# A new order for the calls of a decoder layer's loop body, on four compute queues

## The chip, the cores and the metric

One core of one Trainium2 chip runs the whole program: TensorE (PE in the profile, its weight loads PEld), VectorE (DVE), ScalarE (ACT), GpSimd (POOL), and SyncE (SP), whose queue issues all DMAs. Each engine runs its own queue in program order and waits at semaphores. The metric is the device time of one execution in microseconds; lower is better.

## The reference

Three sublayers, each followed by a layernorm, on x of shape [32, 256, 512] and a context of the same shape:

```python
# 1: minLSTM in log space, per channel, along the 256 positions
f, i, h = x @ W_f.T + b_f, x @ W_i.T + b_i, x @ W_h.T + b_h
diff  = softplus(-f) - softplus(-i)
log_f, log_i = -softplus(diff), -softplus(-diff)
log_h = cumsum(log_f) + cumlogsumexp(log_i + log_g(h) - cumsum(log_f))
x = layernorm(x + exp(log_h))
# 2: mLSTM-style attention, 8 heads of 64, x the queries, the context keys and values
ig, fg = gates(concat(x, ctx, ctx))
log_D = tril(cumsum(logsigmoid(fg))_s - cumsum(logsigmoid(fg))_t + ig_t);  m = max_t(log_D)
C = (q k^T / 8) * exp(log_D - m)
out = C / (max(|sum_t C|, exp(-m)) + 1e-6) @ v
x = layernorm(x + layernorm_per_head(out) * norm_w)
# 3: linear layer with a low-rank addition to its weight
x = layernorm(x @ (W + up_aux @ lora_up @ lora_down @ down_aux).T + b)
```

## The kernel before, in words

The 32 sequences go in 16 pairs of two; a pair is 512 tokens, four tiles of 128. A turn of the loop body, `step(q)`, holds three stages of three different pairs, so that each engine has work from all: stage a of pair q+1 (the recurrence), stage b of pair q (attention), stage f of pair q-1 (the linear layer), and the beginning of stage a of pair q+2 (the first of its four channel blocks). Turns 0, 1, 14 and 15 are written out, 2 to 13 are a loop; turn 0 has no stage f, turn 14 starts no pair 16, turn 15 has no stage a.

Each engine has its own `step(q)`, which is a list of calls written out by hand; the order of that list is the order of the queue. What an engine waits for stands inside the called helper.

- **Stage a.** For channel block c (0 to 3) and gate n (0 f, 1 i, 2 h), `a_product(q, c, n, part)` issues three fp16 matmuls per part (high and low halves, L557 to L559), 4 parts to a product, into one of three PSUM banks. ScalarE: `a_exp`, `a_soft` (an exp and a ln pass), `a_exp_diff`, `a_forget`. VectorE: `a_cap` (L1377, a minimum on `soft`), `a_cap_diff` (L1381, the same on `fgate`), `a_gate` (L1395, L1398; frees the bank), `a_scan` (L1408 `neg_in`, then two scans L1413 into `hid`). GpSimd: `a_diff` (L1858). Then `a_turn_hidden` turns `hid`, `a_norm`, `a_mean`, `a_rstd`, `a_shift`, `a_apply` make x1.
- **Stage b.** `b_turn_ctx`, `b_turn_x1` turn context and x1; ScalarE (`b_split_hi`) and VectorE (`b_split_lo`, L1441) split the result into fp16 halves. `b_gates_ctx`, `b_gates_x1` (L611, waits for the last two lo splits), `b_turn_gates`, `b_pre`, `b_decays`, `b_cumulate`, `b_a`, `b_rows`, `b_max`, `b_max_back`, `b_gap` make the decays and their maximum. Per pair of heads: `b_spread_max`, `b_decay` (ScalarE), `b_mask` (GpSimd, L1869), `b_scores` (L668), `b_weights` (L1504), `b_values` (L692 to L694). Then `b_take_out`, `b_head_moments`, `b_head_stats`, `b_head_rstd`, `b_head_norm` (L1549, L1555, L1557, writes `hn`) and, on GpSimd, `b_add` (L1885, L1892).
- **Stage f.** `stats2_of`, `rstd2_of`, `shift2_of` (L1573, two columns), `apply2`, `f_turn_x2`, `f_split_x2`, `f_last` (product with the folded weight; bias in its first matmul), `f_take`, `f_out_stats`, `f_rstd3`, `f_shift3` (L1613, four columns), `f_out`. In turn 0 `prep_last` prepares that weight instead (identity and low-rank part in the same bank).

Turned tiles and scores share two PSUM banks X[0] and X[1], dealt alternately to the uses in the order of `X_ORDER`; a turn or a scores call waits until the use two before has been read (`x_free`, set by VectorE's lo split, `b_weights` or `a_norm`). VectorE stands thus between one use of a bank and the next. `b_add(q-1, 1)` on GpSimd starts when `b_head_norm(q-1, 1)` ends, `b_add(q, 0)` when `b_head_norm(q, 0)` ends, `a_diff(q, c)` when gates and scan c-1 are done.

Of the kernel before, what the change touches and what calls it, by code (L numbers as in the profile page):

```python
# [52 lines left out]
class Steps:  # L53
# [54 lines left out]
def bass_decoder_postln(nc, x, ctx_in, W_f, b_f, W_i, b_i, W_h, b_h, igate_w, igate_b, fgate_w,  # L108
# [7 lines left out]
    with ExitStack() as stack:  # L116
# [278 lines left out]
        def _(sp):  # L395
# [21 lines left out]
            def step(q):  # L417
# [4 lines left out]
                if a:  # L422
                    sp.wait_ge(att_full, q * GROUPS + GROUPS // 2)
                    load_ctx(q + 1, 0)
# [42 lines left out]
        def _(pe):  # L467
# [271 lines left out]
            def step(q):  # L739
                a, turn, f = stages(q)  # L740
                xb = x_step(q)
                if a:
                    a_products(q + 1, 1, 0, xb)
                    a_product(q + 1, 1, 1, 0, xb)
                    a_product(q + 1, 1, 1, 1, xb)
                    a_product(q + 1, 1, 1, 2, xb)
                b_turn_ctx(q, 0, xb)
                if a:
                    a_product(q + 1, 1, 1, 3, xb)
                b_turn_ctx(q, 1, xb)  # L750
                if a:
                    a_product(q + 1, 1, 2, 0, xb)
                b_turn_ctx(q, 2, xb)
                if a:
                    a_product(q + 1, 1, 2, 1, xb)
                b_turn_ctx(q, 3, xb)
                if a:
                    a_product(q + 1, 1, 2, 2, xb)
                b_turn_x1(q, 0, xb)
                if a:  # L760
                    a_product(q + 1, 1, 2, 3, xb)
                    a_product(q + 1, 2, 0, 0, xb)
                b_turn_x1(q, 1, xb)
                if a:
                    a_product(q + 1, 2, 0, 1, xb)
                    a_product(q + 1, 2, 0, 2, xb)
                    a_product(q + 1, 2, 0, 3, xb)
                b_turn_x1(q, 2, xb)
                b_turn_x1(q, 3, xb)
                b_gates_ctx(q, xb)  # L770
                b_gates_x1(q, xb)
                if a:
                    a_product(q + 1, 2, 1, 0, xb)
                    a_product(q + 1, 2, 1, 1, xb)
                b_turn_gates(q)
                if a:
                    a_product(q + 1, 2, 1, 2, xb)
                    a_product(q + 1, 2, 1, 3, xb)
                    a_product(q + 1, 3, 0, 0, xb)
                b_cumulate(q)  # L780
                if a:
                    a_product(q + 1, 3, 0, 1, xb)
                    a_product(q + 1, 2, 2, 0, xb)
                b_rows(q)
                if a:
                    a_product(q + 1, 2, 2, 1, xb)
# [4 lines left out]
                if a:  # L791
                    a_product(q + 1, 3, 0, 2, xb)
# [4 lines left out]
                if a:  # L797
                    a_product(q + 1, 2, 2, 2, xb)
                    a_product(q + 1, 2, 2, 3, xb)
                b_max_back(q)  # L800
# [4 lines left out]
                if a:  # L805
                    a_product(q + 1, 3, 0, 3, xb)
                if f:
                    f_turn_x2(q - 1, 3, xb)
                else:
                    prep_last(3)  # L810
                b_spread_max(q, 0, 0)
                if a:
                    a_product(q + 1, 3, 1, 0, xb)
                b_scores(q, 0, 0, xb)
                if a:
                    a_product(q + 1, 3, 1, 1, xb)
# [5 lines left out]
                if a:  # L822
                    a_product(q + 1, 3, 1, 2, xb)
                    a_product(q + 1, 3, 1, 3, xb)
                if f:
                    f_last(q - 1, 0, 2, xb)
                b_spread_max(q, 0, 2)
                if f:
                    f_last(q - 1, 0, 3, xb)
                b_scores(q, 0, 1, xb)  # L830
                if f:
                    f_last(q - 1, 1, 0, xb)
                b_spread_max(q, 0, 3)
                if f:
                    f_last(q - 1, 1, 1, xb)
                    f_last(q - 1, 1, 2, xb)
                if a:
                    a_product(q + 1, 3, 2, 0, xb)
                if f:
                    f_last(q - 1, 1, 3, xb)  # L840
                if a:
                    a_product(q + 1, 3, 2, 1, xb)
                b_scores(q, 0, 2, xb)
                if a:
                    a_product(q + 1, 3, 2, 2, xb)
                    a_product(q + 1, 3, 2, 3, xb)
                b_values(q, 0, 0, xb)
                if turn:
                    a_turn_x(q + 2, 0, xb)
                b_values(q, 0, 1, xb)  # L850
                if turn:
                    a_turn_x(q + 2, 1, xb)
                b_values(q, 0, 2, xb)
                b_values(q, 0, 3, xb)
                b_scores(q, 0, 3, xb)
                b_values(q, 0, 4, xb)
                if turn:
                    a_turn_x(q + 2, 2, xb)
                b_values(q, 0, 5, xb)
                b_values(q, 0, 6, xb)  # L860
                if turn:
                    a_turn_x(q + 2, 3, xb)
                b_values(q, 0, 7, xb)
                b_scores(q, 1, 0, xb)
                b_spread_max(q, 1, 0)
                if turn:
                    a_product(q + 2, 0, 0, 0, xb)
                    a_product(q + 2, 0, 0, 1, xb)
                if f:
                    f_last(q - 1, 2, 0, xb)  # L870
                if turn:
                    a_product(q + 2, 0, 0, 2, xb)
                if f:
                    f_last(q - 1, 2, 1, xb)
                b_spread_max(q, 1, 1)
# [4 lines left out]
                b_scores(q, 1, 1, xb)  # L880
                if turn:
                    a_product(q + 2, 0, 0, 3, xb)
                if f:
                    f_last(q - 1, 3, 1, xb)
                if a:
                    a_turn_hidden(q + 1, 0, xb)
                if f:
# [4 lines left out]
                b_scores(q, 1, 2, xb)  # L892
                b_spread_max(q, 1, 3)
                if turn:
                    a_product(q + 2, 0, 1, 0, xb)
                if turn:
                    a_product(q + 2, 0, 1, 1, xb)
                b_values(q, 1, 0, xb)
                if turn:
                    a_product(q + 2, 0, 1, 2, xb)  # L900
                b_values(q, 1, 1, xb)
# [3 lines left out]
                if turn:  # L905
                    a_product(q + 2, 0, 1, 3, xb)
                    a_product(q + 2, 0, 2, 0, xb)
                    a_product(q + 2, 0, 2, 1, xb)
                b_values(q, 1, 2, xb)
                if a:  # L910
                    a_turn_hidden(q + 1, 3, xb)
                b_values(q, 1, 3, xb)
                if turn:
                    a_product(q + 2, 0, 2, 2, xb)
                if turn:
                    a_product(q + 2, 0, 2, 3, xb)
                b_scores(q, 1, 3, xb)
                b_values(q, 1, 4, xb)
# [42 lines left out]
        def _(act):  # L961
# [175 lines left out]
            def step(q):  # L1137
# [833 lines left out]
```

## Time and profile before

| what | value |
|---|---|
| median of 3 runs | 1569.17 us (1565.95 to 1571.63) |
| profiled execution | 1572.65 us, span 1570.9 us |
| mean granted TensorE clock | 0.876 of full speed |
| instructions | 25942 |
| TensorE, VectorE, ScalarE, GpSimd busy | 86%, 73%, 67%, 24% of the span |

Times in the profile count from the first instruction of the span. Busy time of TensorE includes matmuls at the lower clock, so a busy TensorE isn't a fast one; the granted clock (1.00 is 2.4 GHz, 0.50 is 1.2 GHz) is read beside it. A name in a row like `fgate<-splus` is output and input of an instruction; `[4.16 <-DVE x1T_lo L1441]` at its end is how long the engine sat idle before it, and which instruction ended that.

### The profile page before, as it was taken

To read this page: it belongs to the slowest core of one execution; us is meant where nothing else is said; L and a number is where in the kernel's file an instruction comes from. 1 tells how busy PE (TensorE), PEld (TensorE's weight loads), DVE (VectorE), ACT (ScalarE), POOL (GpSimd) and SP (SyncE) were. 2 spreads that over 40 slices of the span, in tenths; PEclk is the share of its full clock that TensorE was granted. 3 is DMA by queue.
4 is the path that set the end of the run, shared out by engine and by line. 5 is a ranking of instruction groups with operands and counts; after the bars stand their busy time and mean duration, and the time that the engine had idled before them with its cause. 6 is when DMAs were issued, how large, how long until landed. Compare 5 with 4: busy or idle time off the path is not lost.

```text
span 1570.9 us, 25942 instructions
## 1 busy us (share of the span) xinstructions
PE 1354.2 (86%) x8400; PEld 833.9 (53%) x8400; DVE 1147.6 (73%) x2865; ACT 1045.6 (67%) x2201; POOL 379.9 (24%) x434
## 2 busy tenths in 40 slices
PE   5888989898898989889898888989888898988585
PEld 3345546455554645556465555646455564655462
DVE  3655877778787777877777787777778777778655
ACT  3765675767677576767767676776767667676444
POOL 2122232123123212312321231222223222222211
PEclk7998988889898888989888898888889888889587
DMA  7010201212030121103011120301111020010101
GB/s 230 3 54 1 81 1 41 68 41 67 0 107 0 40 67 40 67 0 105 2 40 67 40 67 0 102 5 40 67 40 67 0 89 18 13 68 14 41 1 54
DMA packets 65506, 72.52 MB, mean 46 GB/s; under 512 B 5828, under 2 KB 38596, under 8 KB 65467
## 3 DMA queue, kind: packets, MB, share of 16 engines
q1 hardware_dynamic: 65466, 72.03, 14.0%
q8 instruction: 21, 0.34, 0.1%
q14 instruction: 19, 0.15, 0.0%
HBM read 55.24 MB, written 16.78 MB: 46 GB/s over the span
## 4 chain that ended last, share of the span: by engine, by line
PE 51%; DVE 18%; ACT 14%; issue 11%; DMA 2%; SPq 1%; POOL 1%; DVEq 0%; ACTq 0%; POOLq 0%
PE bank L557 7%; PE bank L558 7%; PE bank L559 7%; DVE neg_in L1408 3%; PE bank L694 3%; PE bank L693 3%; PE bank L692 3%; ACT soft L990 3%; DVE x1T_lo L1441 2%; ACT soft L988 2%; ACT dec L1050 2%; DVE xT_lo L1372 2%; PE bank L545 2%; DVE hid L1413 2%; PE bank L733 2%
## 5 line engine op out<-in xcount | busy, mean ns | idle before, releaser
L557 PE MATMUL bank<-xT_hi,w_hi 128*128 128x512 f16 x768 | 318.3, 414 | 3.9 <-DVE splus L1398 2.9
L558 PE MATMUL bank<-xT_lo,w_hi 128*128 128x512 f16 x768 | 318.4, 415 | 0.0
L559 PE MATMUL bank<-xT_hi,w_lo 128*128 128x512 f16 x768 | 317.4, 413 | 0.0
L1869 POOL TENSOR_SCALAR_AFFINE_SELECT dec<-dec 128x256 f32<-128x256 f32 x256 | 114.0, 471 | 453.1 <-ACT dec L1050 453.1
L1858 POOL TENSOR_TENSOR fgate<-splus 128x512 f32<-128x512 f32 x64 | 85.7, 1339 | 479.9 <-DVE hid L1413 271.1
L1504 DVE SCALAR_TENSOR_TENSOR wts<-bank,dec 128x384 f32<-128x384 f32 x256 | 137.1, 548 | 70.0 <-PE bank L673 47.9
L1048 ACT ACTIVATE dec<-bank,a_tok 128x256 f32<-128x256 f32 x256 | 121.3, 474 | 72.9 <-PE bank L657 72.9
L990 ACT ACTIVATE soft<-soft 128x512 f32<-128x512 f32 x192 | 119.3, 628 | 73.7 <-DVE soft L1377 69.6
L1398 DVE SCALAR_TENSOR_TENSOR splus<-bank,bias_in,soft 128x512 f32<-128x512 f32 x128 | 95.5, 746 | 60.2 <-ACT soft L990 60.1
L559 PEld LDWEIGHTS bank<-xT_hi,w_lo 128*128 128x128 f16 x768 | 80.7, 105 | 107.6 <-issue 29.5
L557 PEld LDWEIGHTS bank<-xT_hi,w_hi 128*128 128x128 f16 x768 | 85.5, 111 | 87.6 <-issue 19.7
L1885 POOL TENSOR_TENSOR hn<-hn,normw_bc 128x1024 f32<-128x1024 f32 x31 | 73.4, 2367 | 219.8 <-DVE hn L1557 219.8
L668 PE MATMUL bank<-x1T_hi,ctxT_hi 64*128 64x256 f16 (+1 forms) x512 | 70.1, 262 | 63.6 <-DVE xT_lo L1372 34.3
L558 PEld LDWEIGHTS bank<-xT_lo,w_hi 128*128 128x128 f16 x768 | 79.7, 104 | 60.3 <-issue 16.7
L694 PE MATMUL bank<-ctx_v,wts 128*128 128x65 f32 x512 | 110.8, 302 | 0.0
L693 PE MATMUL bank<-ctx_v,wts 128*128 128x65 f32 x512 | 110.6, 301 | 0.0
L692 PE MATMUL bank<-ctx_v,wts 128*128 128x65 f32 x512 | 104.0, 289 | 1.8 <-ACT att L1061 1.4
L692 PEld LDWEIGHTS bank<-ctx_v,wts 128*128 128x128 f32 x512 | 93.3, 217 | 14.6 <-ACT att L1061 2.0
L733 PE MATMUL bank<-w_hi,x2T_hi 128*128 128x512 f16 x256 | 99.0, 387 | 0.0
L734 PE MATMUL bank<-w_lo,x2T_hi 128*128 128x512 f16 x256 | 98.1, 383 | 0.0
L735 PE MATMUL bank<-w_hi,x2T_lo 128*128 128x512 f16 x256 | 98.1, 383 | 0.0
L1413 DVE TENSOR_TENSOR_SCAN hid<-fgate,neg_in 128x256 f32<-128x256 f32 x128 | 95.6, 788 | 2.2
(185 smaller groups left out, 3092.9 us busy)
## 6 DMA issues: line engine op xcount, KB each, us to landing
x_in<-in_x_dram SPq DMA_DIRECT2D x16, 1024.0 KB, 6.9
x_res<-in_x_dram SPq DMA_DIRECT2D x16, 1024.0 KB, 6.4
ctx_v<-in_ctx_dram SPq DMA_DIRECT2D x64, 256.0 KB, 3.3
out_dram<-y SPq DMA_DIRECT2D x15, 1024.0 KB, 6.0
x<-in_L_attn_W_f_dram SPq DMA_DIRECT2D x1, 1024.0 KB, 5.7
y<-in_L_attn_W_i_dram SPq DMA_DIRECT2D x1, 1024.0 KB, 10.1
hid<-in_L_attn_W_h_dram SPq DMA_DIRECT2D x1, 1024.0 KB, 12.6
y<-in_L_ffn_W_dram SPq DMA_DIRECT2D x1, 1024.0 KB, 8.4
```

The source lines that it names most:

```text
L557: pe.matmul(to[:, :], hi, xT_hi[:, part, :], start=(part == 0), stop=False)
L558: pe.matmul(to[:, :], hi, xT_lo[:, part, :], start=False, stop=False)
L559: mm = pe.matmul(to[:, :], lo, xT_hi[:, part, :], start=False, stop=(part == CH - 1))
L692: pe.matmul(Z[0][:, col], wts[:, h, 0:P], ctx_v[:, 2 * b, h // 2, own], start=True, stop=True)
L693: pe.matmul(Z[1][:, col], wts[:, h, P:SEQ], ctx_v[:, 2 * b, h // 2, own], start=True, stop=False)
L694: mm = pe.matmul(Z[1][:, col], wts[:, h, SEQ:KQ], ctx_v[:, 2 * b + 1, h // 2, own], start=False, stop=True)
L733: pe.matmul(to[:, :], hi, w_hi[:, 3, part, :], start=False, stop=False)
L990: nc.scalar.activation(to, to, ACT.Ln, bias=1.0).then_inc(ln_ready, 1)
L1048: nc.scalar.activation(dec[:, h, 0:SEQ], Y[:, n * SEQ:(n + 1) * SEQ], ACT.Exp, bias=a_tok[:, 0, row:row + 1])
L1413: V.tensor_tensor_scan(hid[:, c, at], f[:, at], neg_in[:, at], 0.0, ALU.mult, ALU.subtract)\
L1504: V.scalar_tensor_tensor(out=wts[:, h, :], in0=src[:, 0:KQ], scalar=QK_SCALE, in1=dec[:, h, :], op0=ALU.mult, op1=ALU.mult).then_inc(free, 1)
L1869: last = G.affine_select(out=diag, in_=diag, compare_op=ALU.is_ge, fill=0.0, base=0, pattern=[[0, 2], [1, P]], channel_multiplier=-1)
```

## The change

The calls of `step(q)` are put in another order, on TensorE, ScalarE, VectorE and GpSimd; each call keeps its arguments and its conditions. The list `X_ORDER` is broken into other lines and has the same entries in the same order; the SyncE queue joins two conditions into one. Nothing is added or taken away; identity and bias in the last product are in both kernels. The core of the diff (the loop body of TensorE first, then ScalarE, VectorE, GpSimd):

```diff
@@ TensorE
                     a_products(q + 1, 1, 0, xb)
+                    a_product(q + 1, 1, 2, 0, xb)
                     a_product(q + 1, 1, 1, 0, xb)
                     a_product(q + 1, 1, 1, 1, xb)
+                b_turn_ctx(q, 0, xb)
+                b_turn_ctx(q, 1, xb)
                     a_product(q + 1, 1, 1, 2, xb)
+                    a_product(q + 1, 1, 2, 1, xb)
+                b_turn_ctx(q, 2, xb)
+                b_turn_ctx(q, 3, xb)
...
                 b_turn_x1(q, 0, xb)
+                b_turn_x1(q, 1, xb)
+                b_gates_ctx(q, xb)
                     a_product(q + 1, 2, 0, 0, xb)
...
                 b_turn_x1(q, 2, xb)
                 b_turn_x1(q, 3, xb)
-                b_gates_ctx(q, xb)
-                b_gates_x1(q, xb)
                     a_product(q + 1, 2, 1, 0, xb)
                     a_product(q + 1, 2, 1, 1, xb)
+                    a_product(q + 1, 2, 1, 2, xb)
+                b_gates_x1(q, xb)
...
+                    a_turn_x(q + 2, 0, xb)
+                b_spread_max(q, 1, 0)
                     a_product(q + 1, 3, 2, 3, xb)
+                    a_turn_x(q + 2, 1, xb)
                 b_values(q, 0, 0, xb)
                 b_values(q, 0, 1, xb)
                 b_values(q, 0, 2, xb)
                 b_values(q, 0, 3, xb)
+                    a_product(q + 2, 0, 0, 0, xb)
                 b_scores(q, 0, 3, xb)
...
@@ ScalarE
+                    a_exp_diff(q + 1, 0)
+                    a_exp(q + 1, 1, 0)
                     rstd2_of(q - 1, 0, steps_f)
                 b_split_hi(q, 0, xb, "ctxT")
+                b_split_hi(q, 1, xb, "ctxT")
+                    a_soft(q + 1, 1, 0)
                 b_split_hi(q, 2, xb, "ctxT")
                 b_split_hi(q, 3, xb, "ctxT")
+                    b_head_rstd(q - 1, 1, steps_f)
...
@@ VectorE
                 b_split_lo(q, 0, xb, "ctxT")
                 b_split_lo(q, 1, xb, "ctxT")
+                    a_cap_diff(q + 1, 0)
+                    a_gate(q + 1, 1, 0)
                 b_split_lo(q, 2, xb, "ctxT")
-                    a_gate(q + 1, 1, 0)
                 b_split_lo(q, 3, xb, "ctxT")
                     b_head_norm(q - 1, 1, steps_f)
+                    a_cap(q + 1, 1)
                 b_split_lo(q, 0, xb, "x1T")
                 b_split_lo(q, 1, xb, "x1T")
-                    a_cap_diff(q + 1, 0)
-                    a_cap(q + 1, 1)
+                    a_gate(q + 1, 1, 1)
                 b_split_lo(q, 2, xb, "x1T")
+                b_split_lo(q, 3, xb, "x1T")
                     shift2_of(q - 1, 0)
-                b_split_lo(q, 3, xb, "x1T")
...
                 b_weights(q, 0, 5, xb)
+                    a_scan(q + 1, 1, steps_a)
                     f_out_stats(q - 1, 0, steps_f)
+                    a_gate(q + 1, 3, 1)
+                    a_split_x(q + 2, 0, xb)
+                    a_cap(q + 1, 3)
+                    a_split_x(q + 2, 1, xb)
                     f_out_stats(q - 1, 1, steps_f)
...
-                    a_scan(q + 1, 2, steps_a)
-                    a_split_x(q + 2, 0, xb)
-                    a_split_x(q + 2, 1, xb)
...
+                    a_scan(q + 1, 2, steps_a)
+                b_weights(q, 1, 0, xb)
+                b_weights(q, 1, 1, xb)
...
+                b_head_norm(q, 0, steps_b)
                 b_weights(q, 1, 4, xb)
+                    f_shift3(q - 1)
                 b_weights(q, 1, 5, xb)
-                b_head_norm(q, 0, steps_b)
-                    f_shift3(q - 1)
...
+                    a_gate(q + 2, 0, 2)
                     a_gate(q + 2, 0, 1)
-                    a_gate(q + 2, 0, 2)
@@ GpSimd
                     a_diff(q + 1, 1)
+                b_mask(q, 0, 0)
                     a_diff(q + 1, 2)
-                b_mask(q, 0, 0)
...
+                b_mask(q, 1, 0)
                     a_diff(q + 1, 3)
-                b_mask(q, 1, 0)
```

## Rows read from the trace of the kernel before

**Rows 1.** The page: busy us, share of the span, instructions of each engine.

```profile
PE 1354.2 (86%) x8400; PEld 833.9 (53%) x8400; DVE 1147.6 (73%) x2865; ACT 1045.6 (67%) x2201; POOL 379.9 (24%) x434
```

**Rows 2.** Windows: length, busy PE, PEld, DVE, ACT, POOL (count), clock, DMA, GB/s.

```profile
844.04:936.43 92.39, 82.31 (x518) 50.93 (x518) 70.74 (x178) 64.37 (x136) 22.92 (x26) 0.89 0.14 45
...
848.00:857.00 9.00, 9.00 (x35) 4.39 (x31) 4.05 (x12) 5.48 (x12) 1.28 (x1) 0.52 0.00 0
...
887.00:898.00 11.00, 10.67 (x54) 8.07 (x54) 7.84 (x36) 5.82 (x14) 0.77 (x2) 0.53 0.30 88
902.00:936.40 34.40, 32.70 (x230) 20.54 (x228) 29.22 (x77) 27.01 (x56) 10.51 (x11) 1.00 0.23 76
...
111.30:206.10 94.80, 80.36 (x501) 50.15 (x500) 68.22 (x168) 57.56 (x122) 23.99 (x25) 0.87 0.11 34
...
1404.70:1489.00 84.30, 64.27 (x412) 42.59 (x412) 61.38 (x164) 49.63 (x110) 20.55 (x23) 0.78 0.08 26
```

**Rows 3.** Waits of TensorE: us in total, times, longest us.

```profile
PE bank L611 <- DVE x1T_lo L1441: 61.6, 16, 4.2
PE bank L668 <- DVE xT_lo L1372: 34.3, 28, 2.2
```

**Rows 4.** Timeline of TensorE, 921 to 926: start us, us, engine, line, operation.

```profile
921.00 0.38 PE L557 MATMUL bank<-xT_hi,w_hi 128*128 128x512 f16 x1
921.22 0.38 PE L558 MATMUL bank<-xT_lo,w_hi 128*128 128x512 f16 x1
...
925.05 0.65 PE L582 MATMUL bank<-ident,ctx_v 128*128 128x128 f32 x4 [0.65 <-DMA ctx_v<-in_ctx_dram]
```

**Rows 5.** Timeline of VectorE and GpSimd around the x1 splits, 840 to 847.

```profile
840.05 1.22 DVE L1557 TENSOR_TENSOR hn<-hn,s_scale 128x1024 f32<-128x1024 f32 x1
841.20 1.28 DVE L1441 TENSOR_TENSOR x1T_lo<-bank,x1T_hi 128x512 f16<-128x512 f32 x2
841.36 2.37 POOL L1885 TENSOR_TENSOR hn<-hn,normw_bc 128x1024 f32<-128x1024 f32 x1 [11.52 <-DVE hn L1557]
842.39 1.61 DVE L1381 TENSOR_SCALAR fgate<-fgate 128x512 f32<-128x512 f32 x1
843.80 2.40 POOL L1892 TENSOR_TENSOR x<-hn,x 128x1024 f32<-128x1024 f32 x1
843.93 2.56 DVE L1377 TENSOR_SCALAR soft<-soft 128x512 f32<-128x512 f32 x1
```

**Rows 6.** Timeline of VectorE and GpSimd, two stretches with `neg_in`.

```profile
867.45 0.69 DVE L1408 SCALAR_TENSOR_TENSOR neg_in<-fgate,cand 128x512 f32<-128x512 f32 x1
867.63 1.64 POOL L1858 TENSOR_TENSOR fgate<-splus 128x512 f32<-128x512 f32 x1 [17.80 <-DVE hid L1413]
...
881.60 1.27 POOL L1858 TENSOR_TENSOR fgate<-splus 128x512 f32<-128x512 f32 x1 [2.86 <-DVE splus L1398]
881.83 1.59 DVE L1408 SCALAR_TENSOR_TENSOR neg_in<-fgate,cand 128x512 f32<-128x512 f32 x1
```

**Rows 7.** Groups by line: count, busy us, mean ns, idle before them.

```profile
L1504 DVE SCALAR_TENSOR_TENSOR wts<-bank,dec 128x384 f32<-128x384 f32 x256 | 137.1, 548 | 70.0 <-PE bank L673 47.9 <-POOL dec L1869 21.8
...
L990 ACT ACTIVATE soft<-soft 128x512 f32<-128x512 f32 x192 | 119.3, 628 | 73.7 <-DVE soft L1377 69.6
...
L1413 DVE TENSOR_TENSOR_SCAN hid<-fgate,neg_in 128x256 f32<-128x256 f32 x128 | 95.6, 788 | 2.2
L1398 DVE SCALAR_TENSOR_TENSOR splus<-bank,bias_in,soft 128x512 f32<-128x512 f32 x128 | 95.5, 746 | 60.2 <-ACT soft L990 60.1
```

**Rows 8.** Timeline of VectorE, turn 15, 0.54 us into the second `b_add` operation.

```profile
1484.59 1.82 DVE L1573 SCALAR_TENSOR_TENSOR shift<-mv,rstd 128x2 f32<-128x2 f32 x1
```

**Rows 9.** Timeline of TensorE, turn 0.

```profile
150.16 0.40 PE L668 MATMUL bank<-x1T_hi,ctxT_hi 64*128 64x256 f16 x2 [1.78 <-DVE xT_lo L1372]
```

**Rows 10.** Windows of TensorE: length, busy (count), granted clock, DMA, GB/s.

```profile
152.00:163.00 11.00, 10.67 (x52) 0.50 0.30 81
...
1461.00:1505.00 44.00, 27.72 (x138) 0.50 0.10 36
```

More of the change, by code:

```diff
@@ L797, in step @@
                 if a:
[L798 to L800 removed]
+                    a_product(q + 1, 3, 0, 3, xb)
+                    a_product(q + 1, 3, 1, 0, xb)
+                    a_product(q + 1, 3, 1, 1, xb)
                 if f:
@@ L891, in step @@
                     f_last(q - 1, 3, 3, xb)
-                b_scores(q, 1, 2, xb)
-                b_spread_max(q, 1, 3)
                 if turn:
                     a_product(q + 2, 0, 1, 0, xb)
+                if a:
+                    a_turn_hidden(q + 1, 0, xb)
+                if turn:
+                    a_product(q + 2, 0, 0, 2, xb)
+                    a_product(q + 2, 0, 0, 3, xb)
+                b_spread_max(q, 1, 3)
+                b_scores(q, 1, 2, xb)
+                b_values(q, 1, 0, xb)
+                b_values(q, 1, 1, xb)
+                b_values(q, 1, 2, xb)
+                b_values(q, 1, 3, xb)
                 if turn:
                     a_product(q + 2, 0, 1, 1, xb)
-                b_values(q, 1, 0, xb)
-                if turn:
                     a_product(q + 2, 0, 1, 2, xb)
-                b_values(q, 1, 1, xb)
+                    a_product(q + 2, 0, 1, 3, xb)
                 if a:
@@ L1182, in step @@
                 if a:
-                    a_forget(q + 1, 0, steps_a)
-                    a_soft(q + 1, 2, 1)
+                    a_exp_diff(q + 1, 1)
+                    a_exp(q + 1, 2, 2)
                 if f:
                     f_split_x2(0, xb)
+                else:
+                    prep_last_hi(0)
+                if f:
                     f_split_x2(1, xb)
+                else:
+                    prep_last_hi(1)
+                if a:
+                    a_forget(q + 1, 0, steps_a)
+                if f:
                     f_split_x2(2, xb)
+                else:
+                    prep_last_hi(2)
+                if f:
                     f_split_x2(3, xb)
                 else:
-                    prep_last_hi(0)
-                    prep_last_hi(1)
-                    prep_last_hi(2)
                     prep_last_hi(3)
+                if a:
+                    a_exp(q + 1, 3, 0)
                 b_decay(q, 0, 0)
@@ L1243, in step @@
                     f_take(q - 1, 3)
+                if turn:
+                    a_exp(q + 2, 0, 0)
+                b_head_rstd(q, 0, steps_b)
+                if turn:
+                    a_soft(q + 2, 0, 0)
                 b_decay(q, 1, 3)
@@ L1246, in step @@
                     f_rstd3(q - 1, steps_f)
-                if turn:
-                    a_soft(q + 2, 0, 0)
+                if f and not a:
+                    f_out(q - 1)
+                b_take_out(q, 1, 0)
                 if f and a:
                     f_out(q - 1)
-                b_take_out(q, 1, 0)
                 if turn:
                     a_exp(q + 2, 0, 1)
+                    a_soft(q + 2, 0, 1)
                     a_exp(q + 2, 0, 2)
@@ L1257, in step @@
                 if turn:
-                    a_soft(q + 2, 0, 1)
                     a_soft(q + 2, 0, 2)
                 b_take_out(q, 1, 1)
-                if f and not a:
-                    f_out(q - 1)
                 if a:
@@ L1738, in step @@
                 if a:
+                    a_norm(q + 1, 1, xb)
                     a_norm(q + 1, 2, xb)
                     a_norm(q + 1, 3, xb)
+                    a_mean(q + 1)
+                if turn:
+                    a_cap(q + 2, 0)
                 b_weights(q, 1, 6, xb)
                 if a:
-                    a_mean(q + 1)
+                    a_shift(q + 1)
                 b_weights(q, 1, 7, xb)
-                if turn:
-                    a_cap(q + 2, 0)
                 b_head_moments(q, 1, 0)
                 if turn:
+                    a_gate(q + 2, 0, 2)
                     a_gate(q + 2, 0, 1)
-                if a:
-                    a_shift(q + 1)
-                if turn:
-                    a_gate(q + 2, 0, 2)
                 if isinstance(q, int):
```

225 lines of the change are left out of this document (91 added, 134 removed), and 9 rows, old and new, of the table X_ORDER.

## The prediction, made before the change was run

> **What bounds the kernel now.** I read the page's busy line first: TensorE is busy 86% of the span, the other queues clearly less [rows 1]. An 86% that includes slow matmuls says little, so next came the windows, with the granted clock beside the busy time. One steady turn of the loop body lasts 92.4 us; there TensorE is busy 82.31 us at a mean granted clock of 0.89 [rows 2]. So about 10.1 us are idle, and (1 - 0.89) x 92.39 = 10.2 us are lost to the lower of the two clock levels, some 0.6 of them inside a pause; that leaves 82.31 - 9.6 = 72.7 us of matmuls at 2.4 GHz. The slow part is two stretches of about 10 us at half clock, most of each is a row (clock 0.52 and 0.53 [rows 2]).
>
> The table of waits names what comes ahead of each: L611, the gates' product from x1T_lo, waits up to 4.2 us, 61.6 us in all, and L668, the scores, waits up to 2.2 us for xT_lo [rows 3]. A pause of 4.16 us stands ahead of the first slow stretch, 2.14 us ahead of the second. TensorE thus pays for each pause twice: 4.2 + 4.8 us and 2.1 + 4.8 us of the turn's 19.7 us above 72.7. The other 3.8 us are small pauses, of which the wait for the context DMA, 0.65 us, is one [rows 4].
>
> The timeline shows why VectorE is late with x1T_lo. b_head_norm(q-1,1) ends with the hn product at 841.27; GpSimd starts its two operations of b_add at 841.36 and 843.80; two x1T_lo pass unharmed, but cap_diff (fgate) takes 1.61 us and cap (soft) 2.56 us, each ending 0.3 us after the GpSimd operation that ran when it came [rows 5]. They should take about 0.4. The last two x1T_lo come behind them, when cap ends at 846.5. It is an exclusive hold, and the first to start keeps it: neg_in at 867.45 is normal (0.69) and the GpSimd subtraction that came 0.18 us later stretches to 1.64; at 881.60 the subtraction is first, keeps its 1.27, and neg_in takes 1.59 [rows 6]. That neg_in stands in a_scan(2), ahead of the xT_lo that the second pause waits for.
>
> **What the change does, part by part.** No instruction is added, removed or resized; the list of bank uses is the same list broken into other lines, and the SyncE queue issues the same transfers at the same semaphores. So the DMA pause of 0.65 us stays: seven products still stand between the last values product and the first context turn. The sum is all about waits. I followed the new order of one steady turn, with start-to-start times from the trace: a product 3 x 0.216 = 0.65 [rows 4], a lo split 0.6 to 0.65 [rows 5], a gate about 0.66 and a ScalarE exp-and-ln pair about 1.2 [rows 7], whose means include some 0.07 to 0.1 of overlap. Zero is TensorE's first product (q+1,1,0).
>
> First half. VectorE now ends the old turn with gates (0,2) and (0,1), at 1.6; moments, stats2 and head_stats end at 6.1; cap_diff(0), now between context splits 1 and 2, starts at 7.6 with GpSimd idle and costs 0.4 in place of 1.6. After gate (1,0) and splits 2 and 3, head_norm ends at 12.65. cap(1) follows directly. It starts where x1T_lo started before, 0.07 us ahead of the end of hn, and GpSimd 0.09 us after it [rows 5]; like neg_in at 867.45 it comes first and takes 0.4, and b_add pays up to 0.4. x1T_lo 0 and 1 are done at 14.25, gate (1,1) at 14.9, x1T_lo 2 and 3 at 16.75. TensorE has four products (2,0), the last x1 turns and three products (2,1) ahead of the x1 gates and reaches them at 17.2. The pause of 4.16 goes, the 0.57 in front of the third x1 turn too, and nothing is left to make the clock fall there: 4.7 + 4.8 = 9.5 us.
>
> What is late next: shift2(0) now comes after the last x1T_lo, inside the second b_add operation. The same small instruction at 1484.59 was held 1.82 us in that place [rows 8]; here b_add's two operations end at 12.75 + 0.4 + 2 x 2.4 = 17.95, so from 16.75 it is held 1.2. Gate (1,2) behind it is late by 0.45 for product (2,2,0). The decay chain (pre, exp, cap, ln, decay) then makes the cumulate matmul wait 0.55.
>
> Second half. The xT turns stand earlier, and between them and scores(0,3) TensorE has four values products and product (q+2,0,0,0), some 3.2 us, with a spread and a product between the two turns; on VectorE a_scan(2) is moved behind the xT splits. After weights(0,5), at 41.4, VectorE has scan(1), 0.7 + 1.25 us and 0.4 behind a mask, one bn_stats, a gate, xT_lo 0, cap(3), xT_lo 1, and is there at 46.6; TensorE comes to scores(0,3) at 46.2. A wait of 0.45 in place of 2.14, and no slow stretch: 1.7 + 4.8 = 6.5 us.
>
> Five smaller waits are left, each the place where TensorE's next use of a bank meets VectorE's last reading of it. x2T_lo 3 is done at 31.05 (max chain to 27.3, two splits, the gap behind max_back, two splits), TensorE at scores(0,0) at 30.8: 0.3. Weights 6 behind bn_stats and eight small head moments: 48.7 against 48.5: 0.2. Weights (1,1) behind xT_lo 3 (51.1), cap_diff(3), scan(2) and weights (1,0), each weights about 0.46 [rows 7]: 54.4 against 53.9: 0.55. The first a_norm behind head_stats: 62.2 against 61.7: 0.5. Weights (1,6) behind cap(0): 0.15.
>
> f_shift3 is the one placement that I price as a loss. Before, it stood directly behind head_norm(q,0); now weights(1,4) is between them, 0.46 us, and b_add(q,0) starts first. By the row of 1.82 [rows 8] and the 2.37 of the GpSimd operation [rows 5] it holds VectorE 1.8 to 1.9 us; weights(1,5) comes late, and so does the hidden turn 2 that needs its bank. Below, it costs nothing, if a mask operation of GpSimd that comes just then delays b_add; above, 2.3. I take 1.9, as the row is the same kind of instruction behind the same kind of operation.
>
> Behind [rows 5] stands a rule of the Trainium skill, "SBUF — State Buffer", section Who interferes with whom: a VectorE operation with two SBUF inputs, or in a two-port mode, and a GpSimd operation exclude one another for a whole instruction, and issue order decides. By that rule the small size of f_shift3 does not save it, and the traces agree with 1.82 us; if the ports were only shared in bandwidth, its 0.15 us would hardly grow and the turn would be 1.9 us shorter.
>
> Sum of one turn: 72.7 + 0.65 + (0.45 + 0.55) + 0.45 + (0.3 + 0.2 + 0.55 + 0.5 + 0.15) + 1.9 = 78.4 us, against 92.2 (from gate turn to gate turn, 206.1 to 1404.7 in 13 turns [rows 2]). 13 x 13.8 = 179 us. The first turn of 94.8 us has the same pause at its end but no x2 work as filler [rows 2]; I take 10, between 0 and 18. The last turn (84.3 us [rows 2]) and the tail have no products to reorder; x1T_lo 3 no longer stands behind the held shift2, some 3 us, between 0 and 6. Prologue and epilogue are the same. The profiled execution took 1572.65 (span 1570.9): 1572.65 - 192 = 1381; the median of the runs shown is 3.5 below the profiled one, so **1377 us**.
>
> **The rivals.**
> *Both pauses go, but one slow stretch stays.* The 1.9 us at hidden turn 2 are long enough: a pause of 1.78 us at 150.16 was followed by half clock from 152 to 163 [rows 9, 10], while the turn's stretch with the 0.65 us pause stayed at 1.00 [rows 2]. Then the turn is 78.4 + 4.8 = 83.2, the total 13 x 9.0 + 13 = 130 less: 1439.
> *cap(1) loses.* If GpSimd starts before it, cap(1) waits 2.4 us, four x1T_lo and gate (1,1) slide, TensorE pauses 1.9 us at the third x1 turn and may fall to half clock: 80.3 to 85.1 a turn, 1402 to 1464. The 0.16 us between the two starts and neg_in's row speak against it. With f_shift3's fall too, a turn is 90, and the total about 1527.
> *f_shift3 slips through* and the waits fall to 3.8: 76.5 a turn, 1352.
> *Slower: the clock never comes back.* Half clock lasts while pauses follow closely: 1461 to 1505 stayed at 0.50 for 44 us, with TensorE busy 27.7 of them [rows 10]. The new order packs VectorE (70.7 us busy now, some 65 without the holds) into a 78 us turn, so its slips reach TensorE more often. A turn with s us at half clock costs 76.5 + s/2, and passes 92.2 at s = 31, against 20 now. With s = 40 it is 96.5, and the total 1572.65 + 13 x 4.3 - 3.5 = 1625. Against it: the pauses that I find are 0.65 or less, but for one.
> *Nothing changes* would need a wait that I put at none to be worth some 14 us; the same few products stand between producer and consumer, so I give it little.
>
> **How the numbers follow.** This kernel's runs spread by 5.7 us; about 0.3% can be told from no change. Chances: forecast with no lasting slow stretch (1345 to 1400) 0.47; one slow stretch left, by f_shift3 or cap(1) (1400 to 1464) 0.30; both left (1464 to 1560) 0.12; f_shift3 slipping through with fewer small waits (under 1345) 0.04; within 0.3% 0.02; slower 0.05. So faster 0.93, same 0.02, slower 0.05. The range reaches into both slow cases, 1335 to 1475; the forecast's own range is 1345 to 1400.
>
> **What would show it.** Right: the wait of L611 for x1T_lo falls from 4.2 to under 0.5 us; the fgate and soft caps are all near 0.4 us, and the GpSimd hn product behind cap(1) is stretched by some 0.3; the wait of L668 for xT_lo is under 0.6; steady turns show clock 1.00 but for their pauses; the shift of four columns (L1613's instruction) is near 1.9 us. Wrong: a soft cap of 2.4 us at the x1 splits (cap(1) lost); a slow stretch after the hidden turns; TensorE pauses over 1 us at places not named here, above all at the decay chain and at the weights behind a scan, where VectorE has least slack.

## The result, and the profile after

The changed kernel takes 1333.43 us, median of 4 runs (1332.12 to 1335.86); the kernel before, beside it, 1569.62 us (4 runs, 1565.95 to 1571.63). The ratio is 0.8499 [0.8479, 0.852]. The forecast was 1377 us, 1335 to 1475. The direction and the main mechanism came out; the forecast was 44 us too slow, and the range ends 1.6 us above the measurement. Two terms of the sum failed: the hold on f_shift3, put at 1.9 us a turn, was not paid in the steady turns, and the smaller waits were put 2.7 us a turn too high.

The busy line of the page, to be read against [rows 1]: TensorE does the same 8400 instructions in 121.5 us less busy time, and the row of granted clocks is at 9 from the fourth slice to the 36th.

```profile
PE 1232.7 (93%) x8400; PEld 765.1 (57%) x8400; DVE 1068.7 (80%) x2865; ACT 1038.7 (78%) x2201; POOL 387.8 (29%) x434
...
PEclk7989999999999999999999999999999999996677
```

Windows of the changed kernel, with the columns of [rows 2]: one steady turn, the first turn, turn 14, and the rest from the gates' turn of turn 15 on.

```profile
925.74:1000.26 74.52, 73.44 (x518) 45.65 (x519) 65.05 (x180) 63.78 (x137) 23.50 (x25) 1.00 0.16 55
...
115.80:196.00 80.20, 70.84 (x499) 44.95 (x498) 60.77 (x163) 56.01 (x121) 23.13 (x25) 0.98 0.12 40
...
1163.00:1238.70 75.70, 60.78 (x406) 42.18 (x404) 60.59 (x165) 49.38 (x111) 20.17 (x24) 0.82 0.09 29
1238.70:1332.00 93.30, 61.43 (x362) 39.08 (x362) 45.72 (x145) 38.69 (x95) 13.35 (x19) 0.72 0.06 23
```

A steady turn now has 1.1 us of idle time on TensorE, at full clock, where [rows 2] had 10.1 us at 0.89. The 13 steady turns take 967.1 us, 74.4 each, and took 1198.5, 92.2 each: 231.5 us come from there. The ends give little: the first turn is 14.2 us shorter, turn 14 is 9.1 shorter, the rest behind it 11.4 longer, prologue and start 4.5 longer. (All of these are read at the first matmul of each gates' turn, which the bounds of the windows meet to within 0.3 us.) Sum 239 us, the difference of the spans (1570.9 and 1332.0).

TensorE's waits. Both rows of [rows 3] are gone from the steady turns; the gates' product from x1T_lo (now L609) waits once, in turn 15. What is left in a steady turn is 0.47 us for weights at scores(1,1), two waits of 0.12 and 0.08, and in six of the 13 turns 0.3 to 0.6 for the context DMA.

```profile
PE bank L666 <- DVE wts L1498: 9.3, 15, 2.1
PE bank L555 <- DVE cand L1389: 8.6, 3, 4.6
PE bank L711 <- ACT x L1081: 8.2, 1, 8.2
PE bank L690 <- ACT att L1045: 7.1, 3, 6.7
...
PE bank L580 <- DMA ctx_v<-in_ctx_dram: 2.5, 6, 0.6
...
PE bank L609 <- DVE x1T_lo L1435: 1.5, 1, 1.5
```

Timeline of VectorE and GpSimd around the x1 splits, the place of [rows 5], and the gates' product that waits for them.

```profile
932.05 1.22 DVE L1551 TENSOR_TENSOR hn<-hn,s_scale 128x1024 f32<-128x1024 f32 x1
933.19 0.42 DVE L1371 TENSOR_SCALAR soft<-soft 128x512 f32<-128x512 f32 x1
933.36 2.49 POOL L1877 TENSOR_TENSOR hn<-hn,normw_bc 128x1024 f32<-128x1024 f32 x1 [9.81 <-DVE hn L1551]
936.22 1.29 DVE L1435 TENSOR_TENSOR x1T_lo<-bank,x1T_hi 128x512 f16<-128x512 f32 x2 [0.75 <-ACT x1T_hi L1006]
937.42 0.87 DVE L1567 SCALAR_TENSOR_TENSOR shift<-mv,rstd 128x2 f32<-128x2 f32 x1
937.86 0.39 PE L609 MATMUL bank<-x1T_lo,gate_w 128*16 128x512 f16 x4
```

cap(1) starts 0.17 us ahead of GpSimd and takes 0.42 us, not 2.56; the GpSimd product pays 0.12. x1T_lo 3 is done at 937.5, TensorE is there at 937.86, with no wait. Product (q+1,1,0) begins at 920.69; from it hn ends after 12.6 us, x1T_lo 3 after 16.8 and TensorE reaches the gates after 17.2. The forecast had 12.65, 16.75 and 17.2.

The place where it missed, f_shift3 behind head_norm(q,0):

```profile
985.49 1.22 DVE L1551 TENSOR_TENSOR hn<-hn,s_scale 128x1024 f32<-128x1024 f32 x1
985.79 1.55 POOL L1861 TENSOR_SCALAR_AFFINE_SELECT dec<-dec 128x256 f32<-128x256 f32 x2 [4.46 <-ACT dec L1034]
987.10 0.26 DVE L1607 SCALAR_TENSOR_TENSOR shift<-mv,rstd 128x4 f32<-128x4 f32 x1
987.32 2.37 POOL L1877 TENSOR_TENSOR hn<-hn,normw_bc 128x1024 f32<-128x1024 f32 x1
```

The mask of dec(1,3) comes to GpSimd 0.30 us after hn has started on VectorE. It is the one shut out this time (1.55 us; the same operation takes 0.77 where nothing is in its way), so `b_add`, queued behind it, starts 0.22 us after f_shift3, which takes 0.26 us where 1.9 had been forecast.

That holds for the steady turns. In turns 14 and 15 the forecast hold did occur: f_shift3 takes 2.07 us at 1209.59 and 2.20 us at 1283.71. In turn 14 ScalarE has no exp and soft of a next pair ahead of decay(1,3); the mask starts at 1206.10, ahead of hn, and is done at 1206.87, so `b_add` starts as soon as hn ends, 0.30 us before f_shift3.

### The profile page after: what moved, and what is told of

The parts are those of the page before. It is cut to its first block and busy times, and to the rows that moved or that the text cites. A ratio compares the mean times of both kernels' runs of the same rounds, so it can differ in the third digit from the quotient of the medians.

```text
span 1332.0 us, 25918 instructions
## 1 busy us (share of the span) xinstructions
PE 1232.7 (93%) x8400; PEld 765.1 (57%) x8400; DVE 1068.7 (80%) x2865; ACT 1038.7 (78%) x2201; POOL 387.8 (29%) x434
## 5 line engine op out<-in xcount | busy, mean ns | idle before, releaser
L555 PE MATMUL bank<-xT_hi,w_hi 128*128 128x512 f16 x768 | 293.6, 382 | 9.4 <-DVE cand L1389 8.6
L1861 POOL TENSOR_SCALAR_AFFINE_SELECT dec<-dec 128x256 f32<-128x256 f32 x256 | 126.8, 519 | 588.7 <-ACT dec L1034 588.6
L556 PE MATMUL bank<-xT_lo,w_hi 128*128 128x512 f16 x768 | 292.8, 381 | 0.0
L557 PE MATMUL bank<-xT_hi,w_lo 128*128 128x512 f16 x768 | 292.5, 381 | 0.0
L555 PEld LDWEIGHTS bank<-xT_hi,w_hi 128*128 128x128 f16 x768 | 80.8, 105 | 87.3 <-issue 17.3
L557 PEld LDWEIGHTS bank<-xT_hi,w_lo 128*128 128x128 f16 x768 | 75.4, 98 | 92.1 <-issue 2.2
L690 PE MATMUL bank<-ctx_v,wts 128*128 128x65 f32 x512 | 101.9, 282 | 7.6 <-ACT att L1045 7.1
L691 PE MATMUL bank<-ctx_v,wts 128*128 128x65 f32 x512 | 101.9, 282 | 0.0
L692 PE MATMUL bank<-ctx_v,wts 128*128 128x65 f32 x512 | 101.9, 282 | 0.0
L1034 ACT ACTIVATE dec<-bank,a_tok 128x128 f32<-128x128 f32 x256 | 94.9, 371 | 0.0
L690 PEld LDWEIGHTS bank<-ctx_v,wts 128*128 128x128 f32 x512 | 81.1, 197 | 17.8 <-ACT att L1045 7.6
L1407 DVE TENSOR_TENSOR_SCAN hid<-fgate,neg_in 128x256 f32<-128x256 f32 x128 | 82.9, 689 | 2.2
```

What stands on the lines that cost most here:

```text
L555: pe.matmul(to[:, :], hi, xT_hi[:, part, :], start=(part == 0), stop=False)
L556: pe.matmul(to[:, :], hi, xT_lo[:, part, :], start=False, stop=False)
L557: mm = pe.matmul(to[:, :], lo, xT_hi[:, part, :], start=False, stop=(part == CH - 1))
L690: pe.matmul(Z[0][:, col], wts[:, h, 0:P], ctx_v[:, 2 * b, h // 2, own], start=True, stop=True)
L691: pe.matmul(Z[1][:, col], wts[:, h, P:SEQ], ctx_v[:, 2 * b, h // 2, own], start=True, stop=False)
L1861: last = G.affine_select(out=diag, in_=diag, compare_op=ALU.is_ge, fill=0.0, base=0, pattern=[[0, 2], [1, P]], channel_multiplier=-1)
```

## The experiments

The theory: a turn's time is its matmuls plus pauses, each with the half-clock stretch that follows it; the pauses come from VectorE being held while GpSimd works, and the change moves the held operations away. Rivals: the reorder of the products on TensorE does it, whatever stands near GpSimd; or f_shift3 never was in danger. Times with "13 turns" are read from the gates' turns in each trace, as above.

**Parts of the change in the kernel before.** Only parts that fit the old lists of the other queues were tried, not a whole new list of one queue against the old ones. First the caps:

```diff
 ScalarE: +a_exp_diff(q + 1, 0) at the head;  -a_exp_diff(q + 1, 0) behind a_soft(q + 1, 1, 1)
 VectorE:
+a_cap_diff(q + 1, 0)
 a_gate(q + 1, 1, 0)
 b_split_lo(q, 3, xb, "ctxT")
 b_head_norm(q - 1, 1, steps_f)
+a_cap(q + 1, 1)
 b_split_lo x1T 0, 1
-a_cap_diff(q + 1, 0)
-a_cap(q + 1, 1)
 b_split_lo x1T 2;  shift2_of(q - 1, 0);  b_split_lo x1T 3
```

> Kernel before, with two VectorE calls moved and one ScalarE call: cap_diff(0) between the context splits, cap(1) directly behind head_norm, exp_diff(0) first on ScalarE. TensorE's list is untouched. Theory (the holds by GpSimd make the pause at the x1 gates, and the clock falls because of the pause): caps 0.4 us each, wait of L611 4.2 down to about 0.8, no slow stretch there; 4 + 4.8 us in each of 14 turns, about 1450. Rival (TensorE's own new order earns the gain, VectorE's list only fits it): no change, 1569. If the pause goes and the clock falls all the same: about 1513.

Measured 1526.26 us, ratio 0.9749 [0.9699, 0.9798]: a third of the expected gain. VectorE, GpSimd and TensorE in that run:

```profile
818.27 0.42 DVE L1378 TENSOR_SCALAR soft<-soft 128x512 f32<-128x512 f32 x1
...
821.00 2.35 POOL L1893 TENSOR_TENSOR x<-hn,x 128x1024 f32<-128x1024 f32 x1
821.28 2.09 DVE L1574 SCALAR_TENSOR_TENSOR shift<-mv,rstd 128x2 f32<-128x2 f32 x1
823.29 0.68 DVE L1442 TENSOR_TENSOR x1T_lo<-bank,x1T_hi 128x512 f16<-128x512 f32 x1
824.11 0.60 PE L611 MATMUL bank<-x1T_lo,gate_w 128*16 128x512 f16 x4 [2.96 <-DVE x1T_lo L1442]
```

The caps are free, but shift2(0), an operation of two elements a partition, is held 2.09 us in their stead, and the old list has it ahead of x1T_lo 3. The pause shrinks from 4.16 to 2.96 us only. Second, the scan alone, and third, both:

```diff
 b_weights(q, 0, 5, xb)
-a_scan(q + 1, 2, steps_a)
 a_split_x(q + 2, 0, xb)
 a_split_x(q + 2, 1, xb)
+a_scan(q + 1, 2, steps_a)
```

> Kernel before, with a_scan(2) moved behind the first two xT splits on VectorE, nothing else. Theory: wait of L668 for xT_lo 2.1 down to about 0.3 and the second slow stretch gone, 1.8 + 4.8 us in 14 turns, about 1477. Rival (TensorE's order): 1569. If the clock falls all the same: about 1544.

> Kernel before with both of these edits, four calls moved. Theory: both pauses and both slow stretches go, the gains add: about 1358, most of the way from 1569 to 1333. Rival: near 1569; if the two overlap (one pause only moves to the other place): 1450 to 1480.

The scan: 1560.35 us, ratio 0.9968 [0.9943, 0.9993], the same for practical purposes: 6 us of some 90 expected. VectorE is ready earlier but now waits for hi split 1, which ScalarE has behind exp_diff(3), itself waiting for GpSimd:

```profile
870.13 0.72 ACT L998 ACTIVATE fgate<-fgate,bias_gap 128x512 f32<-128x512 f32 x1 [1.18 <-POOL fgate L1858]
871.37 0.69 DVE L1372 TENSOR_TENSOR xT_lo<-bank,xT_hi 128x512 f16<-128x512 f32 x1 [1.63 <-ACT xT_hi L969]
872.20 0.29 PE L668 MATMUL bank<-x1T_hi,ctxT_hi 64*128 64x256 f16 x2 [1.07 <-DVE xT_lo L1372]
```

Both: 1503.97 us, ratio 0.9606 [0.9557, 0.9655], where 1358 was expected. The held operations became as short as expected (the cap takes 0.42 us), but the time went to the next operation in the queue. The price of the clock was misread: with the scan alone the pause fell from 2.14 to 1.07 us, and a slow stretch of about 10 us still followed it in every turn. Two more moves follow that chain: shift2(0) behind x1T_lo 3, then on ScalarE hi split 1 ahead of exp_diff(3).

```diff
 VectorE:
-shift2_of(q - 1, 0)
 b_split_lo(q, 3, xb, "x1T")
+shift2_of(q - 1, 0)
 ScalarE (second run only):
-a_exp_diff(q + 1, 3)
 a_split_x(q + 2, 1, xb)
+a_exp_diff(q + 1, 3)
```

> The kernel before with the two moves tried before this (the caps off the x1 splits, scan 2 behind xT splits 0 and 1: 1503.97 us) and one more: shift2(0) goes from ahead of x1T_lo 3 to directly behind it on VectorE. Theory (the hold only changed its victim: shift2(0), held 2.09 us behind b_add, now delays x1T_lo 3 and gates_x1 by 2.96 us, which also brings a slow stretch of 3 us a turn): the wait of L611 falls under 1 us, the slow stretch ahead of the gates goes, and a turn loses some 2.1 us of pause and 1.5 us of clock: 1503.97 - 14 x 3.6 = about 1455 us. Rival (TensorE waits there for something else as well, as gate(1,1) or the x1 turns): the pause stays over 2 us and the time is within 10 us of 1504.

> As the run with shift2(0) behind x1T_lo 3, and on ScalarE exp_diff(3) goes behind hi split 1 of xT in place of ahead of it. Theory (what is left of the second pause, 1.07 us at L668, is hi split 1 queued behind exp_diff(3), which waits for GpSimd's a_diff(3)): the wait of L668 falls under 0.5 us and a turn loses 0.5 to 1.1 us: 7 to 15 us below that run, about 1440 to 1448 if that one is at 1455. Rival (the old places of the xT turns on TensorE are the limit, whatever the other queues do): no change within 4 us, since the wait at the xT turn or the scores only takes another name.

The first gives 1519.54 us (1504.09 to 1525.7), ratio 0.9672 [0.9597, 0.9748], no gain over 1503.97: the theory of that step missed, and the rival, which named gate(1,1) as the next wait, came nearer. The second gives 1448.14, ratio 0.9236 [0.9218, 0.9253], 71 us below it and not 7 to 15. TensorE and VectorE in the first:

```profile
815.53 1.49 DVE L1574 SCALAR_TENSOR_TENSOR shift<-mv,rstd 128x2 f32<-128x2 f32 x1
815.76 0.39 PE L611 MATMUL bank<-x1T_lo,gate_w 128*16 128x512 f16 x4 [0.96 <-DVE x1T_lo L1442]
817.74 0.61 PE L557 MATMUL bank<-xT_hi,w_hi 128*128 128x512 f16 x1 [1.37 <-DVE splus L1399]
851.62 0.32 PE L668 MATMUL bank<-x1T_hi,ctxT_hi 64*128 64x256 f16 x2 [1.07 <-DVE xT_lo L1373]
```

The hold found a third victim: gate(1,1), now behind the held shift2, costs 1.37 us at a product, so 2.33 of the 2.96 us are still paid. And behind the 1.07 us at the scores there is a long slow stretch. Windows of the run with both moves of caps and scan, of the run with shift2 moved, and of the run with hi split 1 moved, in this order: a turn or the stretch behind that pause.

```profile
725.84:815.52 89.68, 81.49 (x520) 50.90 (x519) 68.47 (x177) 63.96 (x136) 23.01 (x25) 0.90 0.14 47
757.00:771.00 14.00, 13.44 (x68) 10.06 (x69) 10.76 (x42) 6.04 (x14) 0.77 (x2) 0.51 0.28 84
```

```profile
852.00:865.00 13.00, 12.67 (x65) 9.52 (x62) 9.78 (x40) 6.03 (x14) 0.77 (x2) 0.50 0.29 95
```

```profile
784.52:869.33 84.81, 76.90 (x520) 47.36 (x519) 67.67 (x178) 64.19 (x136) 23.03 (x25) 0.97 0.15 49
```

In the first of the three that slow stretch of 13 to 14 us comes in every second turn, in the second in every turn, in the third never; the pause is 1.07 us in the first two, and no pause above 0.9 us stands there in the third. This accounts for both misses: shift2's move saved 0.6 us of pauses a turn, but the slow stretch now came in every turn; the last move took that stretch away. Why the clock then stayed up is not shown: the longest pause there fell by 0.2 us only, and in the first of the three runs the same 1.07 us leaves the clock at 1.00 in every second turn. The run of 1448 still has 7.9 us of small pauses a turn (84.81 - 76.90), the larger ones from 0.2 to 1.4 us each, and in five of its 13 turns, this one among them, some 7 us at half clock; the changed kernel has 1.1 us of pauses. That, 83.1 against 74.4 us a turn on the mean, is what the rest of the new order is worth: 8.7 us.

So 121 of the 236 us came from six calls moved on VectorE and ScalarE with TensorE's list as it was, and the rival that TensorE's order does it all is out. The other 115 us need the rest of the new lists, TensorE's among them; which of these calls they need, no run separates.

**Undoing parts of the changed kernel.** The caps back behind x1T_lo 1:

```diff
-a_cap_diff(q + 1, 0)
 a_gate(q + 1, 1, 0)
...
-a_cap(q + 1, 1)
 b_split_lo x1T 0, 1
+a_cap_diff(q + 1, 0)
+a_cap(q + 1, 1)
```

> Changed kernel with the two caps back behind x1T_lo 1 on VectorE, all else new. Theory: caps held 1.6 and 2.5 us again, gate (1,1) and x1T_lo 2 and 3 late by 3.7, TensorE pauses about 3 us at product (2,1) or the x1 gates, clock falls again: 8 us in 14 turns, about 1440. Rival (TensorE's new order hides VectorE's lateness): under 1345.

1400.92 us, ratio 0.8948 [0.8884, 0.9013], 67 us above the changed kernel. The holds are back as they were, and the pause with them:

```profile
826.90 1.61 DVE L1375 TENSOR_SCALAR fgate<-fgate 128x512 f32<-128x512 f32 x1
828.43 2.56 DVE L1371 TENSOR_SCALAR soft<-soft 128x512 f32<-128x512 f32 x1
831.71 0.61 PE L555 MATMUL bank<-xT_hi,w_hi 128*128 128x512 f16 x1 [3.20 <-DVE splus L1392]
```

That is less than the 107 us expected: the pause of 3.2 us is followed by 3 to 7 us at half clock, where the 4.16 of before brought 10.

**f_shift3.** Two runs take away what spared it. In one it goes one place later, behind weights(1,5), well inside `b_add`; in the other decay(1,3), from which the mask comes, goes ahead of exp(0,0) on ScalarE, so that the mask is done before hn.

```diff
 b_weights(q, 1, 4, xb)
+b_weights(q, 1, 5, xb)
 f_shift3(q - 1)
-b_weights(q, 1, 5, xb)
```

```diff
+b_decay(q, 1, 3)
 a_exp(q + 2, 0, 0)
 a_soft(q + 2, 0, 0)
-b_decay(q, 1, 3)
```

> Changed kernel with f_shift3 one place later, behind weights(1,5). It then comes 0.4 us after the start of b_add's first operation. If my price of the hold is right: four-column shift near 1.9 us, VectorE late by that, hidden turn 3 and the last scores late; if TensorE has no slack there, 13 x 1.9 = 25 us more, 1358, with a fall of the clock up to 1420. If TensorE has slack behind weights(1,5): 1333 within 4.

> Changed kernel with decay(1,3) two calls earlier on ScalarE, so that mask(1,3) of GpSimd ends ahead of the hn products. Theory on the failed step (f_shift3 was spared because the mask lost the port to hn and pushed b_add back by 0.6 us): b_add's first operation starts 0.1 us behind hn, f_shift3 is held 1.9 us, hidden turn 2 late: 1358, or 1420 with a fall of the clock. Rival (the hold costs nothing, TensorE has slack for weights(1,5)): f_shift3 held, time 1333 within 4.

The first: 1363.45 us, ratio 0.8692 [0.8671, 0.8714]. The second: 1373.17, ratio 0.876 [0.8727, 0.8793]. VectorE, GpSimd and TensorE in the second:

```profile
859.13 0.77 POOL L1861 TENSOR_SCALAR_AFFINE_SELECT dec<-dec 128x256 f32<-128x256 f32 x2 [2.48 <-ACT dec L1034]
862.80 2.34 POOL L1877 TENSOR_TENSOR hn<-hn,normw_bc 128x1024 f32<-128x1024 f32 x1 [2.90 <-DVE hn L1551]
863.10 2.06 DVE L1607 SCALAR_TENSOR_TENSOR shift<-mv,rstd 128x4 f32<-128x4 f32 x1
865.69 0.66 PE L570 MATMUL bank<-ident,hid 128*128 128x128 f32 x4 [1.79 <-DVE wts L1498]
```

The mask is out of the way, `b_add` starts 0.30 us ahead of f_shift3, and f_shift3 takes 2.06 us; TensorE pauses 1.79 us at the hidden turn, the place the forecast named. In the first of the two runs it takes 2.12 us and the pause is 1.71; the steady turns are 76.6 us and 77.5 us against 74.4. The forecast's price of the hold (1.8 to 1.9 us) was right to some 0.2 us, and in six of the 13 steady turns of the second run the clock falls as well; what was wrong is that the steady turns would pay it.

Two more runs put f_shift3 directly behind head_norm(q,0), without and with the early mask:

> The changed kernel with f_shift3 directly behind head_norm(q,0) on VectorE, ahead of weights(1,4), and nothing else. Theory (f_shift3 cost nothing because GpSimd's b_add started after it; ahead of weights(1,4) it starts earlier still): same time, 1333 us within 3, its instruction near 0.26 us. Rival (0.46 us earlier it meets the mask operation of GpSimd in place of b_add, or pushes weights(1,4) out): VectorE held 0.8 to 1.5 us there, 1345 to 1355 us.

> The changed kernel with decay(1,3) ahead of exp(0,0) on ScalarE, as in the run that gave 1373.17 us, and f_shift3 directly behind head_norm(q,0). Theory (the 40 us of that run are the hold on f_shift3 behind b_add, 2.06 us, and what follows it): ahead of weights(1,4) the shift starts before GpSimd's b_add, takes about 0.26 us, and the time is back at 1333 to 1338 us. Rival (the earlier decay itself costs, as ScalarE's exp(0,0) and gate (0,0) come late): 1355 to 1375 us. Third possibility: b_add starts within the wake of hn before the shift, which is then held 2.3 us: 1370 to 1380 us.

They give 1327.67 us, ratio 0.847 [0.8453, 0.8486], and 1334.53, ratio 0.851 [0.8494, 0.8526]. With the early mask the operation takes 0.15 us, from 0.17 us ahead of GpSimd:

```profile
842.54 1.23 DVE L1551 TENSOR_TENSOR hn<-hn,s_scale 128x1024 f32<-128x1024 f32 x1
843.68 0.15 DVE L1607 SCALAR_TENSOR_TENSOR shift<-mv,rstd 128x4 f32<-128x4 f32 x1
...
843.85 2.38 POOL L1877 TENSOR_TENSOR hn<-hn,normw_bc 128x1024 f32<-128x1024 f32 x1 [2.90 <-DVE hn L1551]
```

So 39 of the 40 us of the early mask are the hold and its wake: the move of one instruction by one place takes them back. The early mask is not quite free, though: with f_shift3 in the same place it costs 6.9 us (1334.53 against 1327.67). The changed kernel leans on the mask being late, and on f_shift3 standing no later than it does.

The first of the two was expected at 1333 and is 5.8 us faster. In turns 14 and 15 f_shift3 is no longer held (0.16 and 0.36 us there). By the profiles turn 14 is 1.8 us shorter and the rest behind it 2.1, with the wait for att described next at 4.4 us in place of 6.7; the 13 steady turns are 2.7 us shorter together, and where these come from was not followed up.

**The ends.** In turn 15 the att of TensorE's values product (L690) waits 6.7 us, since the new ScalarE list has f_out ahead of the last two take_outs. In turn 0 product (1,2,0) waits 4.6 us for cand.

```diff
 ScalarE, last turn: f_out(q - 1) behind b_take_out(q, 1, 1), not ahead of b_take_out(q, 1, 0)
 TensorE, turn 0 (second run also): a_product(q + 1, 1, 2, 0) behind the products (1,1,0) and (1,1,1)
```

> Changed kernel with f_out of turn 15 back behind the last take_out, as before the change. Theory: the TensorE pause of 6.7 us for take_out(1,0) at the end, behind f_out that waits for the shift, goes; 6 to 10 us less, 1323 to 1327. Rival (the end is bound by the last layernorm chain of VectorE and GpSimd): 1333 within 3.

> The same, and in turn 0 product (1,2,0) behind the two products (1,1), as before the change. Theory: the pause of 4.6 us for cand at the start of turn 0 goes, 3 to 5 us less than the run without it: 1319 to 1323. Rival (the start only moves the wait to the next call): same as without it.

1327.57 us, ratio 0.8465 [0.8443, 0.8486], and 1325.41, ratio 0.8446 [0.8425, 0.8466]. The wait for att goes; the one for cand gives way to 2.2 us for splus a little later, and the second edit alone is within the spread of the runs. Together with f_shift3 directly behind head_norm:

> The changed kernel with the three edits that gave something by themselves: f_out of turn 15 behind the last take_out (1327.57), product (1,2,0) of turn 0 behind the two (1,1) products (with the former 1325.41), and f_shift3 directly behind head_norm(q,0) (1327.67, of which 2.7 us lie in the 13 steady turns and the rest at the end). Theory (they stand at different places, so the gains add): 1333.4 - 8.0 - 5.7 = 1320 us, 1317 to 1323. Rival (the gain of f_shift3 at the end of the program is the same wait for att that the move of f_out takes away): only the 2.7 us of the steady turns add, 1322 to 1326.

1322.32 us, ratio 0.8412 [0.8398, 0.8426]: the best version found, 16% below the kernel before and 11 us below the changed one. In its profiled execution, the longest of the four (1327.38), the 13 steady turns take 967.2 us, as in the changed kernel, so there the 2.7 us that f_shift3's move alone had shown did not come again: most of the 11 us are the ends'. The sum of the single gains would be 1320; the difference is within the spread of the runs, though f_shift3's move and f_out's both shorten the wait for att and so share a part.

## Where the prediction was right, and where it was wrong

*Both big pauses and both slow stretches go*: right. 4.16 and 2.14 us are gone, the clock is 1.00 in the steady turns, and the starting order of cap(1) and `b_add` came out as forecast, 0.17 us apart (forecast 0.16). The runs in the kernel before add that this took more of the order around it: the same two moves alone leave 2.96 and 1.07 us.

*shift2(0) held 1.2 us*: 0.87 us, and with no wait behind it.

*f_shift3 held 1.9 us*: this step failed. In the steady turns the instruction takes 0.26 us, because dec's mask was shut out by hn and kept `b_add` back. The prediction had that case, as the bound below ("if a mask operation of GpSimd that comes just then delays b_add") and as a rival at 1352, but priced the hold as the likeliest, and never followed ScalarE's decay(1,3) to see when the mask comes. The runs that let the mask go early or the shift late measured 2.06 and 2.12 us and 1363 to 1373 us in all: the size was right, the order of starts was not. By the Trainium skill, "SBUF — State Buffer", section Who interferes with whom, a VectorE operation with two SBUF inputs contends with a GpSimd operation that reads SBUF, and issue order decides which of them blocks; the 1.55 us of the mask and the 2.06 us of f_shift3 agree. Both sides of that lock have to be timed.

*The smaller waits, 3.8 us in sum with the DMA*: this step failed too, by its size; 1.1 measured. Weights (1,1) were put at 0.55 and are 0.47, the DMA at 0.65 and is nil to 0.6; x2T_lo 3 (0.3) is 0.12 and the first a_norm (0.5) is 0.08; the waits of the decay chain (0.55), gate(1,2) (0.45), xT_lo 1 (0.45) and two of weights (0.2 and 0.15) are nil. VectorE ends xT_lo 1 some 45.8 us after product (q+1,1,0), not 46.6, and TensorE is there after 46.0. Each of these waits was a difference of two sums of many durations. The means included 0.07 to 0.1 us of overlap per instruction, as the prediction said; that this is what made the sums too long is likely, but was not shown for each wait. Together they were 2.7 us too high. Against it the matmuls of a turn take 73.4 us, not 72.7, 0.7 too low.

Per turn: 78.4 - 1.9 - 2.7 + 0.7 = 74.5, measured 74.4. Over 13 turns that is 52 us too slow: 25 by f_shift3, 35 by the smaller waits, and 9 the other way by the matmuls, so the errors partly cancel.

*The ends*: 13 us were to come from the first turn and the tail; 7.4 came (14.2 + 9.1 - 11.4 - 4.5), 5.6 fewer. The first turn gained more than 10; the tail, for which no loss was seen, waits 6.7 us for att behind f_out, at half clock. With f_out moved the tail takes 88.2 us and not 93.3, so some 6 of its 11.4 us have another cause, which stays open. 52 - 5.6 = 46 us is the miss of the span, to a rounding (1378.9 forecast, 1332.0 measured).

f_shift3 slipping through alone was priced at 1352; the range's low end, 1335, left 1.3 us a turn beyond that for smaller waits, which were 2.7 too high. With both terms at what was measured the sum gives 1377 - 13 x (1.9 + 2.7) = 1317.

## What to carry to other kernels

Where two engines shut each other out, as VectorE and GpSimd do here, list the starts of both around each place, back to what releases them, before pricing a hold: a hold does not go away with one move, it goes to the next operation behind it, here from the caps to a shift of two columns and then, as a delay, to the gate queued behind it. A wait that is the difference of two long hand sums is worth pricing only beyond the error of these sums; below that give it nothing and keep it in the upper bound. And a pause of about 1 us can be followed by a slow stretch many times its length, so remove the last one too, and look at the ends of the loop separately, as the list made for the steady turn also stands there.

## What was not expected of the hardware

The length of a half-clock stretch differed with the case: about 10 us behind the pause of 4.16 us, 3 to 4 us behind one of 2.96 (the caps moved), 3 to 7 behind one of 3.20 (the caps back), 13 to 14 us behind one of 1.07, and that one in every second turn or in every turn by kernel (about 10 us in every turn with the scan moved alone). A pause of 1.71 us (f_shift3 one place later) left the clock at 1.00 in all steady turns, one of 1.79 (the mask early) in seven of 13. No run here separates what decides it.
